# Moving one table column of three tiles in four from GpSimd's gathers to row fetches issued by ScalarE, with a ring of 16 and 40 sums kept back

## The diff under test

For every tile but the first of each group (47 of 64) GpSimd gathers 124 columns, and ScalarE fetches the 125th row by row. `begin` moves the column's 128 byte places into one partition; each call of `some()` then loads eight of them into registers and issues eight DMAs of 1 KB. The calls stand behind ScalarE's activations: 16 in the expert loop of `l0ffn`, 12 in that of `l1ffn` and 16 in `search`; `finish()` issues what is left when the stage is over. The fetched column lands in one of two new buffers. The ring has 16 slots instead of 18, `RESERVE` is 40 instead of 84, and VectorE's `bound()` places no sum of a fetched column before the stage that fetches it.

```diff
-RING = 18
+RING = 16
+BY_ACT = BY_POOL - 1
+STEP = 8
-RESERVE = 84
+RESERVE = 40
...
+        act_rows = sb("act_rows", [P, 2, 2 * P])
+        act_places = b2_all[96:97, 0:P].bitcast(U32)
...
                     nc.scalar.activation(hidden[n % 3], ps[n % 2], ACT.Gelu, bias=C(bias, n)).then_inc(A.sem, 1)
+                    if blocks == 2:
+                        rows_of_act[0].some()
...
                         nc.scalar.activation(tmp[2 + e % 2], ps[0], ACT.Relu, bias=C("f1b1", e)).then_inc(A.sem, 1)
+                        rows_of_act[0].some()
...
                         nc.scalar.activation(tmp[e % 2], ps[1], ACT.Relu, bias=C("f1b2", e)).then_inc(A.sem, 1)
+                        rows_of_act[0].some()
...
                     ins.then_inc(A.sem, 1)
+                    rows_of_act[0].some()
+                    rows_of_act[0].some()
...
+        act_tiles = [t for gr in groups for t in gr.tiles[1:]]
+        by_pool = [(t, r) for t in range(B) for r in range(BY_ACT if t in act_tiles else BY_POOL)]
...
+            def begin(self, t):
+                self.t, self.at, n = t, 0, act_tiles.index(t)
+                _, k, h, half = row_of(BY_ACT)
+                src = place_cur[:, t % GRAPHS, h - (HEADS - 2), k - (TOPK - 2):k - (TOPK - 2) + 1]
+                self.act.wait_ge(places_out, 2 * (t + 1))
+                self.act.dma_start(act_places, src).then_inc(act_places_in, 16)
+
+            def some(self):
+
+                if self.at == P:
+                    return
+                n = act_tiles.index(self.t)
+                if self.at == 0:
+                    self.act.wait_ge(act_places_in, 16 * (n + 1))
+                    if n >= 2:
+                        self.act.wait_ge(sums_done, act_tiles[n - 2] * PER_TILE + BY_ACT + 1)
+                _, places = nc.values_load_multi_w_load_instructions(
+                    act_places[:, self.at:self.at + STEP], engines=[mybir.EngineType.Activation], min_val=0,
...
+                for p, place_of_row in enumerate(places, self.at):
+                    self.act.dma_start(act_rows[p:p + 1, n % 2, :].bitcast(U8),
+                                       table_bytes[bass.ds(place_of_row, ROW_BYTES)].unsqueeze(0))\
+                        .then_inc(act_rows_full[n % 4], 16)
+                self.at += STEP
...
+            elif r == BY_ACT:
+                a = act_tiles.index(t)
+                row = act_rows[:, a % 2, :]
+                dve.wait_ge(act_rows_full[a % 4], 16 * P * (a // 4 + 1))
...
+            if kind in ("l0ffn", "l1ffn", "search") and what.number:
+                k = 1 + ("l0ffn", "l1ffn", "search").index(kind)
+                mid = groups[what.number - 1]
+                if kind == "search" and at_once(what):
+                    step = ("attend", mid.tiles[2])
+                if k < mid.size:
+                    fetch_before[step] = mid.tiles[k]
...
-                    return min(looked[0] * PER_TILE, (attended[0] + 2) * PER_TILE + 2 * (TOPK - 1))
+                    fetched = [t * PER_TILE + BY_ACT for t in act_tiles[rows_fetched[0]:][:1]]
+                    return min(looked[0] * PER_TILE, (attended[0] + 2) * PER_TILE + 2 * (TOPK - 1), *fetched)
```

More of the change, by code:

```diff
@@ L207, in build @@
         sums_done = sem("sums_done")
+        act_rows = sb("act_rows", [P, 2, 2 * P])
+        act_places = b2_all[96:97, 0:P].bitcast(U32)
         places_out = sem("places_out")
+        act_places_in = sem("act_places_in")
+        act_rows_full = [sem(f"act_rows_full{k}") for k in range(4)]
         places_in = sem("places_in")
@@ L1193, in row_of @@
             return n // PER_TILE, r // 2, 2 * pair + r % 2, r % 2
+        act_tiles = [t for gr in groups for t in gr.tiles[1:]]
+        by_pool = [(t, r) for t in range(B) for r in range(BY_ACT if t in act_tiles else BY_POOL)]
+        gather_of = {tr: g for g, tr in enumerate(by_pool)}
         def gather_pool(pool):
[L1196 to L1206, removed]
+            for g, (t, r) in enumerate(by_pool):
+                if r == 0:
+                    pool.wait_ge(lookup[t][2].sem, lookup[t][2].at("idx"))
+                if g >= RING:
+                    t_before, r_before = by_pool[g - RING]
+                    pool.wait_ge(sums_done, t_before * PER_TILE + r_before + 1)
+                _, k, h, half = row_of(r)
+                c = h * TOPK + k
+                pool.indirect_dma_start(ring[:, g % RING, :], None, table_d,
+                                        bass.IndirectOffsetOnAxis(lookup_slot(idx_cur, t)[:, c:c + 1], 0))\
+                    .then_inc(ring_full[g % RING], 16)
         table_bytes = table_d.rearrange("r d -> (r d)").bitcast(U8)
@@ L1236, in rows_sync, with __init__, finish @@
                             .then_inc(rows_full[t % 16], 16)
+        class RowsOfAct:
+            def __init__(self, act):
+                self.act, self.t, self.at = act, None, P
+            def begin(self, t):
[14 more added lines that the diff above has]
+                    act_places[:, self.at:self.at + STEP], engines=[mybir.EngineType.Activation], min_val=0,
+                    max_val=(HEADS * NUM_KV - 1) * ROW_BYTES, skip_runtime_bounds_check_because=
+                    "a lookup's number is a pair of key numbers under 128 each and a head number")
+                for p, place_of_row in enumerate(places, self.at):
[3 more added lines that the diff above has]
+                self.at += STEP
+            def finish(self):
+                while self.at < P:
+                    self.some()
+        rows_of_act = []
         def sum_dve(dve, n):
@@ L1243, in sum_dve @@
             r = n % PER_TILE
-            if r < BY_POOL:
-                g = t * BY_POOL + r
+            if (t, r) in gather_of:
+                g = gather_of[t, r]
                 row = ring[:, g % RING, :]
                 dve.wait_ge(ring_full[g % RING], 16 * (g // RING + 1))
+            elif r == BY_ACT:
+                a = act_tiles.index(t)
+                row = act_rows[:, a % 2, :]
+                dve.wait_ge(act_rows_full[a % 4], 16 * P * (a // 4 + 1))
             else:
@@ L1456, in build @@
         order = [step for p in range(PASSES) for step in pass_of(p)]
+        fetch_before = {}
+        for step in order:
+            kind, what = step[:2]
+            if kind in ("l0ffn", "l1ffn", "search") and what.number:
[5 more added lines that the diff above has]
+                    fetch_before[step] = mid.tiles[k]
         starts = {sum(len(pass_of(q)) for q in range(p)): p for p in range(PASSES)}
@@ L1532, in _ @@
                 ch.n = 1
+                rows_of_act.append(RowsOfAct(act))
                 for n, step in enumerate(order):
@@ L1540, in _ @@
                             x_load(act, groups[p])
+                    if step in fetch_before:
+                        rows_of_act[0].begin(fetch_before[step])
                     if kind == "attend":
@@ L1557, in _ @@
                         ACT_OF[what.number][kind](act, ch)
+                    if step in fetch_before:
+                        rows_of_act[0].finish()
                     if kind == "l2gnn" and what is not groups[-1]:
@@ L1565, in _ @@
                 due, done, looked, attended, started = [0.0], [0], [0], [0], [0]
+                rows_fetched = [0]
                 def bound():
-                    return min(looked[0] * PER_TILE, (attended[0] + 2) * PER_TILE + 2 * (TOPK - 1))
+                    fetched = [t * PER_TILE + BY_ACT for t in act_tiles[rows_fetched[0]:][:1]]
+                    return min(looked[0] * PER_TILE, (attended[0] + 2) * PER_TILE + 2 * (TOPK - 1), *fetched)
                 def sums(upto):
@@ L1635, in _ @@
                         DVE_OF[what.number][kind](dve, ch, fill)
+                    rows_fetched[0] += step in fetch_before
         nc.all_engine_barrier()
```

## The computation

```python
kv_scores, indices = _pk(x, Wq_pk, pk_keys)          # 8 heads x 16 numbers for each token
ind = indices + offsets[None, None, :, None]         # rows of one table of 8 * 128 * 128
k = jnp.einsum('bnhk,bnhkd->bnhd', kv_scores, keys_table[ind])
v = jnp.einsum('bnhk,bnhkd->bnhd', kv_scores, values_table[ind])
sim = jnp.einsum('bihd,bjhd->bhij', q, k)            # causal softmax follows
out = jnp.einsum('bhij,bjhd->bhid', attn, v)
```

## Where the time went without the edit

| | |
|---|---|
| median of 3 runs | 10409.04 us (10403.23 to 10428.39) |
| the profiled execution | 10406.52 us, span 10404.7 us |
| busy: VectorE, GpSimd, TensorE, ScalarE | 74%, 73%, 49%, 23% of the span |
| gathers of GpSimd | 8000, busy 7609.0 us |
| idle of GpSimd before them | 2735.9 us, of which 1850.6 us "issue" |
| sums of VectorE (the largest of three forms) | 7104, busy 3182.1 us, 485 ns each |

### Profiler output for the unedited kernel

How to read it: one execution, slowest core, us unless ns; L and a number is a source line. 1 busy time by engine, 2 the same in 40 slices (tenths; PEclk the granted TensorE clock), 3 DMA queues, 4 the chain that set the end, 5 groups by cost and what they waited for, 6 DMA issues and landing times. The chain is left out here.

```text
span 10404.7 us, 146591 instructions
## 1 busy us (share of the span) xinstructions
PE 5049.6 (49%) x22416; PEld 3598.0 (35%) x22416; DVE 7652.4 (74%) x28523; ACT 2401.8 (23%) x4508; POOL 7611.0 (73%) x8013
## 2 busy tenths in 40 slices
PE   5343445364554635545364453645445364442426
PEld 3232333243333423333243333433333243331325
DVE  3877687777878777786776877777786776867565
ACT  2121222122222212222122222222222122221213
POOL 0776777777777777777777777777777777777775
PEclk7666667676666757666576665767667676665657
DMA  1333333333333333333333333333333333333333
GB/s 53 108 109 92 109 110 108 109 110 109 110 109 108 110 109 110 109 108 110 109 110 109 110 108 109 110 109 109 109 108 109 109 110 109 109 108 108 109 108 86
DMA packets 487737, 1108.75 MB, mean 107 GB/s; under 512 B 181097, under 2 KB 230385, under 8 KB 486386
## 3 DMA queue, kind: packets, MB, share of 16 engines
q0 software_dynamic: 384000, 1049.09, 34.8%
q1 hardware_dynamic: 79634, 38.82, 1.4%
q10 hardware_dynamic: 23136, 11.47, 0.4%
HBM read 1094.46 MB, written 4.19 MB: 106 GB/s over the span
## 5 line engine op out<-in xcount | busy, mean ns | idle before, releaser
L1204 POOL DMA_INDIRECT ring<-in_table_dram,idx_cur x8000 | 7609.0, 951 | 2735.9 <-issue 1850.6
L1257 DVE SCALAR_TENSOR_TENSOR ps<-ring,wgt_cur,ps 128x256 f32<-128x256 f32 x7104 | 3182.1, 485 | 1738.5 <-DMA ring<-in_table_dram,idx_cur 1688.3
L321 PE MATMUL ps<-wbig,tmps 128*128 128x128 f32 (+1 forms) x8832 | 1290.6, 328 | 1210.0 <-ACT tmps L1093 954.0
L321 PEld LDWEIGHTS ps<-wbig,tmps 128*128 128x128 f32 (+1 forms) x8832 | 1221.5, 238 | 1661.8 <-ACT tmps L1093 987.2
L484 PE MATMUL ps<-ident,xn 128*128 128x128 f32 x512 | 144.8, 435 | 1569.1 <-DVE xn L465 1569.1
L321 PE MATMUL ps<-xq,wbig 128*128 128x128 f32 x2048 | 470.3, 412 | 834.1 <-DVE place L1131 567.1
L321 PEld LDWEIGHTS ps<-xq,wbig 128*128 128x128 f32 x2048 | 419.9, 309 | 882.6 <-DVE place L1131 571.5
L321 PE MATMUL ps<-xnT,wbig 128*128 128x512 f32 (+5 forms) x1054 | 695.5, 759 | 45.9 <-ACT xnT L478 33.1
L659 ACT ACTIVATE tmps<-ps,cols 128x512 f32<-128x512 f32 (+2 forms) x646 | 427.7, 662 | 1079.8 <-PE ps L321 1078.8
L484 PEld LDWEIGHTS ps<-ident,xn 128*128 128x128 f32 x512 | 91.4, 216 | 1599.6 <-DVE xn L465 1595.5
L670 DVE SCALAR_TENSOR_TENSOR x<-ps,sml,x 128x128 f32<-128x128 f32 x1408 | 397.4, 344 | 143.7 <-PE ps L321 130.6
(11 more groups left out here) (244 smaller groups left out, 9038.5 us busy)
## 6 DMA issues: line engine op xcount, KB each, us to landing
sync_rows<-in_table_dram SPq DMA_DIRECT2D x24576, 1.0 KB
ring<-in_table_dram,idx_cur POOLq DMA_INDIRECT x8000
wbig<-in_wbig_dram SPq DMA_DIRECT2D x1, 10027.0 KB, 29.1
out_dram<-x ACTq DMA_DIRECT2D x15, 256.0 KB, 3.0
adj_row<-in_adj_dram ACTq DMA_DIRECT2D x14, 256.0 KB
b_all<-place_cur SPq DMA_DIRECT2D x192, 0.5 KB
x<-in_x_dram ACTq DMA_DIRECT2D x12, 256.0 KB, 3.0
wbig<-in_wbig_dram SPq DMA_DIRECT2D x1, 1793.5 KB
```

What stands on the lines that cost most here:

```text
L321: return nc.tensor.matmul(out, lhsT, rhs, start=start, stop=stop, skip_group_check=True)
L1204: pool.indirect_dma_start(ring[:, g % RING, :], None, table_d, bass.IndirectOffsetOnAxis(lookup_slot(idx_cur, t)[:, c:c + 1], 0))\
L1257: nc.vector.scalar_tensor_tensor(acc, row, w, acc, ALU.mult, ALU.add)\
```

## Expected

The prediction took GpSimd's gathers to bound the kernel: 10409 us, less 59 for 47 gathers removed, plus 135 for stalls of 9 us in each of 15 passes, gives 10485 us, range 10345 to 10640.

## Timing with the edit

Run time went up by 1.6%.

The changed kernel takes 10574.23 us (median of 4 runs, 10568.16 to 10583.2) against 10406.48 us before: a ratio of 1.0161, 95% interval 1.0148 to 1.0174, so 168 us slower. The profiled execution has a span of 10570.7 us, 166.0 us above that of the kernel before.

A forecast was written before the change was run, and what follows sets the result against it.

The forecast's parts named there:

- GpSimd sets the time: Whole kernel: GpSimd's 8000 gathers, 1.261 us apart, bound the time; only its longest wait, 39.2 us, is a real stall.
- a gather is worth 1.26 us: GpSimd's gathers: the 47 removed save 47 x 1.261 = 59 us, if GpSimd never stalls.
- eight fetches set the activations of `l0ffn` 3.7 us apart: ScalarE in `l0ffn`: fetches of 2.5 to 3.2 us plus 0.69 us activation; 16 activations spread over 56 us, not 35.
- a loss of 9 us in each of 15 passes: GpSimd behind `l0ffn`: its 49 gathers last 62 us, it stops near 5477; 135 us lost in all.
- the sum's reach: Whole program: only `l0ffn`'s 135 us is added as loss; fetches in `search` and `l1ffn` add nothing.
- `search` hides its fetches and `l1ffn` nearly does: Stages `search` and `l1ffn`: `search` waits for VectorE anyway, so its fetches are hidden; `l1ffn` nearly hides its own.
- the sum of 10485 us: Whole kernel: forecast time, 10409 - 59 + 135 = 10485 us.
- The smaller reserve hardly matters: VectorE's sums: `RESERVE` of 40 costs hardly anything, since the sums placed per pass barely exceed its cap.
- The strongest way to the other side: ScalarE issues during activations, a step takes 3.2 us, the ring covers it: 10355 us; faster overall had chance 0.36.
- 10409 - 59: Whole kernel: the starting time of 10409 us less the 59 us for 47 gathers removed, without the stall term.
- two issuers may slow each other: SyncE and ScalarE: SyncE issues nearly all the time, so a second issuer may slow both; no size or chance given.

## Review

### Why the prediction was right in its direction and too small in its size

The main cause: eight row fetches behind each of `l0ffn`'s 16 activations set them 3.72 us apart, the loop lasts 55.8 us instead of 35.2, VectorE waits for it longer than the 16 slots of the ring can bridge, and GpSimd, which sets the time, stops. That is 132 us in 15 passes in the trace; with those fetches taken out the kernel without fetches in its last groups falls by 108 us, from 10478 to 10370 us, though 15 gathers come back. The second cause, nearly as large, is the end of the program: 101 us of stalls, and 96 us less time with three fetched columns taken out there. Against both stand the 59 us that the 47 gathers save.

Point by point:

- That GpSimd sets the time and a gather is worth 1.26 us was right: gathers keep a pace of 1.25 us wherever they don't stall, and fewer gathers and longer gaps add up to 165 of the 166 us between the spans.
- That eight fetches set the activations of `l0ffn` 3.7 us apart was right as a number (3.72 us), and so was what follows: a loss of 9 us in each of 15 passes, 135 us, was forecast, and 7.4 to 9.9 us each, 132 us, was measured. What the 3.7 us were made of was wrong, and the number came out by luck. The forecast took about 3.0 us for eight fetches with their register loads, from SyncE's 0.32 to 0.39 us a row, and added 0.69 us for the activation. In the trace the eight issues alone take 2.65 to 2.98 us and the register load before them 0.72 to 0.83 us, which fills the step; the activation runs beside the load and adds nothing. In the last group, with activations of 0.37 us, the step is 3.71 us all the same.
- The step that failed is the sum's reach. It said that `search` hides its fetches and `l1ffn` nearly does, and put both at nothing for the whole program; that was argued for full passes, and the last passes have smaller groups and other stages. There the fetch that `search` should hide falls into an attention stage, as one burst of 128 rows and 58.7 us; a square root waits behind it, and GpSimd stops for 38 us. And `l1ffn` of the last group is an expert loop in which VectorE has no sums to place: GpSimd stops for 31 us, and for 15 more behind a burst of the rows left over. With six smaller stalls these are 101 us that the sum of 10485 us does not hold. The kernel without fetches in the last groups took 10478 us, close to that sum, in part by luck: the stalls behind `l1ffn` (16 us) and the gain in the first group's lookups (17 us), neither in the sum, nearly cancel.
- "The smaller reserve hardly matters" was wrong by a smaller amount. With the ring of 16 and the reserve of 40 alone the kernel before became 22 us faster, since a stall of 39 us in the first group's lookups shrank to stalls of 20 us; with the reserve put back to 84 in the changed kernel that stall came back (43 us) and the time rose by 58 us. The argument looked only at full passes here too.
- In the full passes, `search` does hide its fetches and `l1ffn` nearly does: 17 small stalls, most of them behind `l1ffn`, cost 16 us. With fetches in those two stages of the full passes alone (29 columns, and the new settings) the kernel took 10370 us, 38 us less than before. 22 us of that are the settings'; the fetches gain the other 16 us, by the trace all of it in `search`, since the stalls behind `l1ffn` cost there what its columns save.
- The strongest way to the other side, issues that run during the activation and a step of 3.2 us that the ring covers, did not come. ScalarE's stream does go on during the activation, but with the register load: one activation starts at 5467.67 us and takes 0.69, the load takes 0.72 from 5467.73, the first issue comes at 5468.55, the eight take 2.79, and the next activation starts at 5471.38. (The 10355 us given for that way is 5 us more than 10409 - 59.)
- That two issuers may slow each other was raised and did not happen: SyncE took 0.382 us for a row beside ScalarE's fetches and 0.393 us without.

What is not settled: how the 101 us divide between the bursts and the loop without sums, and how the 16 us divide between `search` and `l1ffn`, was read from the traces and not run apart; and the ring was not varied by itself.

### What to carry to other kernels

Work that is moved to an idle engine is paid for by whoever waits for that engine next: price a step of the loop it goes into, lengthen the loop by it, and compare the time in which the consumer then frees no buffer with what the ring bridges. Read from a trace which parts of the step run side by side before adding them: here the engine's own activation ran beside the register load and dropped out of the sum. The same 128 fetches cost next to nothing where the engine waited for its consumer anyway (`search`) and 9 us where the consumer waited for it (`l0ffn`). And walk the first and last iterations of a software pipeline by themselves: stages with no slots for the moved work turn it into one burst, here 38 us for a single column.

### What the runs showed of the hardware that was not expected

ScalarE's instruction stream does not stop while an activation runs. In the loop shown above each load of eight byte places starts 0.01 to 0.3 us after its activation and takes 0.72 to 0.83 us, and in all 16 steps the activation (0.69 us) ends before the load does.

DMA issue on two engines side by side cost neither anything that could be seen. SyncE's row fetches have a median record of 225 ns in both kernels; SyncE's longest grew from 368 to 463 ns. ScalarE's have a median of 223 ns and follow each other every 313 ns (median, the first of each eight left out), whether SyncE issues within 0.9 us of them (4160 cases) or not (276). The Trainium skill (Perfetto Trace Analysis, DMA Instruction — HWDGE) says that the descriptor generator is a shared block which an issue locks for itself, and that the recorded time includes the wait for the lock. The medians here show no such wait; if there was any, it was rare.
